# Order of token stores, weight loads and weight splitting in an attention and mixture-of-experts kernel

**Profiler page.** How to read it: one execution, slowest core, us unless ns; L and a number is a source line. 1 busy time by engine, 2 the same in 40 slices (tenths; PEclk the granted TensorE clock), 3 DMA queues, 4 the chain that set the end, 5 groups by cost and what they waited for, 6 DMA issues and landing times. The chain is left out here.

```text
span 779.2 us, 12412 instructions
## 1 busy us (share of the span) xinstructions
PE 606.5 (78%) x4106; PEld 485.4 (62%) x4106; DVE 414.9 (53%) x1016; ACT 292.1 (37%) x691; POOL 279.1 (36%) x253
## 2 busy tenths in 40 slices
PE   3698779999406479699979988899596878999960
PEld 3587679899304356467556746665375767899950
DVE  6428934544285566455745535470473594444426
ACT  3254125555201034334433434256143521555530
POOL 3265667777309100100010000000033765777760
PEclk9989899999857689899989998999878988999995
DMA  8224123353436905450625170500012411333338
GB/s 240 69 83 117 41 68 103 106 173 102 153 122 221 154 2 182 63 82 17 190 37 82 47 189 10 83 1 3 14 51 82 138 29 28 106 105 103 102 98 314
DMA packets 50597, 76.18 MB, mean 98 GB/s; under 512 B 6528, under 2 KB 28896, under 8 KB 50528
## 3 DMA queue, kind: packets, MB, share of 16 engines
q1 hardware_dynamic: 42352, 54.74, 26.8%
q0 software_dynamic: 7808, 20.61, 8.7%
q10 hardware_dynamic: 384, 0.13, 0.1%
HBM read 46.23 MB, written 29.10 MB: 97 GB/s over the span
## 5 line engine op out<-in xcount | busy, mean ns | idle before, releaser
L1533 DVE TENSOR_REDUCE peak<-psum 128x1 f32<-128x128 f32 (+3 forms) x256 | 112.5, 485 | 88.5 <-PE psum L1351 84.2
L1348 PE MATMUL psum<-kx,qx 127*128 127x256 f32 (+2 forms) x256 | 90.1, 411 | 16.0 <-DMA qx<-extended_qk 14.8
L1270 ACT ACTIVATE probs<-psum 128x896 f32<-128x896 f32 x64 | 58.7, 917 | 53.1 <-PE psum L1375 53.0
L451 POOL TENSOR_TENSOR b_wglo<-raw,b_wghi 128x704 fp32r<-128x704 f32 x1 | 1.7, 1684 | 173.9 <-ACT b_wghi L519 173.9
L1372 PE MATMUL psum<-qx,kx 128*128 128x512 f32 (+1 forms) x128 | 45.4, 438 | 22.5 <-DMA qx<-neg_peak 18.9
L1348 PEld LDWEIGHTS psum<-kx,qx 127*128 127x128 f32 x256 | 47.3, 206 | 18.8 <-issue 15.0
L1233 POOL TENSOR_TENSOR x<-x,bo 128x1024 f32<-128x1024 f32 (+1 forms) x4 | 9.4, 2344 | 133.3 <-DVE xt L163 133.2
L114 PE MATMUL psum<-a_eguhi,a_xnlo 128*128 x156 | 48.5, 352 | 3.2 <-issue 1.7
L114 PE MATMUL psum<-b_eguhi,b_xnlo 128*128 x156 | 47.8, 348 | 3.2 <-DVE b_xnlo L931 1.5
L1351 PE MATMUL psum<-mask_b,ident_b 128*128 128x128 bf16 x256 | 50.0, 237 | 0.0
L1401 PE MATMUL psum<-probs,vx 128*32 128x128 f32 (+3 forms) x512 | 39.9, 462 | 1.7 <-DVE peak L1533 1.7
(11 more groups left out here) (352 smaller groups left out, 1848.6 us busy)
## 6 DMA issues: line engine op xcount, KB each, us to landing
extended_qk<-qkhi SPq DMA_DIRECT2D x32, 256.0 KB, 2.3
kx<-extended_qk SPq DMA_DIRECT2D x16, 384.0 KB, 9.0
qx<-extended_qk SPq DMA_DIRECT2D x16, 384.0 KB, 10.9
extended_qk<-qklo SPq DMA_DIRECT2D x16, 256.0 KB, 2.0
raw<-in_wg SPq DMA_DIRECT2D x16, 176.0 KB, 2.4
raw<-in_wu SPq DMA_DIRECT2D x16, 176.0 KB, 2.5
raw<-in_wd SPq DMA_DIRECT2D x16, 176.0 KB
x<-in_x SPq DMA_DIRECT2D x4, 512.0 KB, 6.8
```

Of the source, the lines that this page charges most:

```text
L1270: nc.scalar.activation(pr[:, off[0]:off[2]], psum[:, BANK_EARLY[s % 2]:BANK_EARLY[s % 2] + 2, :] .rearrange("p a c -> p (a c)")[:, 0:off[2 ...
L1348: pe.matmul(psum[:, bank, col:col + keys], qx[u][0:PEAK_ROW, t * UH + j, i * P:(i + 1) * P], kx[u][0:PEAK_ROW, j, 0:keys], start=col == 0, ...
L1533: last = nc.vector.reduce_max(peak[:, at:at + 1], psum[:, ring[m % len(ring)], col:col + (i + 1) * P], AX_X)
```

**Timings so far.**

| | before |
|---|---|
| median of three runs (lowest to highest) | 786.74 us (783.56 to 787.08) |
| the profiled execution, its span | 781.05 us, 779.2 us |
| PE busy | 606.5 us, 78% |
| DVE busy | 414.9 us, 53% |
| ACT busy | 292.1 us, 37% |
| POOL busy | 279.1 us, 36% |
| layer a, first 110 us: a_egulo (one of the two kinds of expert piece) | x8, mean 1705 ns |
| layer a, first 110 us: a_edlo (the other kind) | x8, mean 1594 ns |

**Reference program.**

```python
def ffn(h):                                   # h: 2048 tokens x 256
    scores = sigmoid(h @ gate_w.T)            # 8 experts
    topk_w, topk_idx = top_k(scores, 2)
    topk_w = topk_w / (topk_w.sum(-1) + 1e-20) * 2.5
    shared = silu(h @ shared_wg.T) * (h @ shared_wu.T) @ shared_wd.T      # 352 hidden units
    e = silu(einsum('td,efd->etf', h, exp_wg)) * einsum('td,efd->etf', h, exp_wu)   # 176 hidden units each
    all_out = einsum('etf,edf->etd', e, exp_wd)
    picked = all_out[topk_idx, arange(T)[:, None]]
    return shared + (topk_w[..., None] * picked).sum(1)

x = x + 0.5 * ffn(layernorm(x))
x = x + attention(layernorm(x))               # 16 heads, causal, ALiBi
x = x + 0.5 * ffn(layernorm(x))
```

**Change tried.** SyncE's queue now issues the stores of chunks 1, 2 and 3 behind the loads of pieces 6, 7 and 8; before they stood behind pieces 7, 11 and 15. GpSimd and ScalarE split five pieces instead of three ahead of the shared expert's steps. The other 14 were split two by two after steps 0 to 7, and are now split after steps 0 to 3 (two, three, two, two), 9 (two) and 10 (three). Step 10's splitting stands ahead of the first gather on GpSimd, which is after step 10 too.

```diff
+FIRST_PIECES = 5
+STORE_AFTER = {6: 1, 7: 2, 8: 3}
+SPLIT_AFTER = {0: (5, 6), 1: (7, 8, 9), 2: (10, 11), 3: (12, 13), 9: (14, 15), 10: (16, 17, 18)}
...
         def split_after(n):
 
-            return (3 + 2 * n, 4 + 2 * n) if n < E else ()
+            return SPLIT_AFTER.get(n, ())
...
                 store_tokens(0)
-                load_next = RING
-                for c in range(1, NCH):
-                    for n in range(load_next, min(load_next + 4, PIECES)):
-                        sp.wait_ge(wlo_done, split_upto[n - RING])
-                        load_piece(n, w_loaded[n % RING])
-                    load_next = min(load_next + 4, PIECES)
-                    store_tokens(c)
-                for n in range(load_next, PIECES):
+                for n in range(RING, PIECES):
                     sp.wait_ge(wlo_done, split_upto[n - RING])
                     load_piece(n, w_loaded[n % RING])
+                    if n in STORE_AFTER:
+                        store_tokens(STORE_AFTER[n])
...
-                for n in range(3):
+                for n in range(FIRST_PIECES):
                     split_piece(n)
```

**Estimate beforehand.** The prediction took the chain of waits through VectorE, a store and TensorE as the bound in both feed-forward layers. 8 + 4 - 5 = 7 us a layer, 14 us in two, from 786.7 gave about 773 us, range 765 to 782.

**After the run.** New time over old: 0.9851, so faster.

| | before | after |
|---|---|---|
| median of four runs (lowest to highest) | 786.91 us (783.56 to 787.40) | 771.54 us (769.23 to 773.62) |
| the profiled execution, its span | 781.05 us, 779.2 us | 771.69 us, 769.9 us |

The ratio after to before is 0.9851, with a 95% interval of 0.9807 to 0.9896. The two traces lie only 9.3 us apart (779.2 - 769.9), since the traced execution of before, 781.05 us, was shorter than any of the four timed ones. What follows accounts for those 9.3 us; the other 6 us of the medians' difference lie between executions. No trace here shows them, but the granted clock of the executions does in part: the traced one of before had a mean granted clock of 0.896, while thirteen later executions of the same kernel ran from 780.82 us at 0.898 over 786.47 us at 0.888 to 791.99 us at 0.876.

What follows compares the result with a forecast made beforehand.

Steps and rivals of the forecast that it cites:

- Main cause: SyncE's queue in both feed-forward layers: chunk 1's store goes out once its tokens are normalised, ending TensorE's 7.3 us wait.
- The first term: Early part of each feed-forward layer: TensorE's 7.3 us wait goes, full clock adds perhaps 0.7 us; 8 us gained.
- The second term: Routing, steps 4 to 8: without splitting, operations run at their short times, taking 4 us off TensorE's 6.6 us waits.
- The third term: End of each layer: three splits ahead of the first gather start it 4 to 5.5 us later; 5 us lost.
- The strongest way to the other side: Step 10: piece 18's load holds ScalarE, some 8 us more a layer, routing gains nothing; 797 us; slower: 0.04.

**Why the prediction was right.**

The prediction was 773 us with a range of 765 to 782; 771.54 us was measured. The main cause it named is the one that the runs show, while each of its three terms was mis-sized, and the errors cancel.

Three parts of a feed-forward layer are told apart below: the early part, up to the addition of chunk 0's shared output; the routing, from there to the last slot table; and the end, from there to the third expert block's hidden product. Layers a and b are the first and the second feed-forward layer.

**Main cause: the early store of chunk 1's tokens.** Before, the store stood in SyncE's in-order queue behind the load of piece 7, which waited for the split of piece 3 after step 0. VectorE waited 9.5 us for the token buffer, and TensorE 7.3 us behind it. With the three stores alone moved the kernel took 768.3 us against 786.47 us, the whole gain or more. With the stores left behind the old pieces but five pieces split ahead, so that the same store could leave early, it took 766.75 us; in the two layers 3.1 and 3.5 us of that gain lay in the early part, 2.8 and 2.1 us in the routing. So either edit frees the store, and which of them does it in the full change, which has both, was not separated. With the later splitting alone spread anew and the store as late as before it took 791.34 us.

**The first term, 8 us a layer for the early part.** With the stores alone moved the early part was 5.3 and 7.2 us shorter in the two layers; in the full change only 4.3 and 3.0 us. The prediction had looked at ScalarE's early splits and said that they had slack, and not at GpSimd's. The 0.7 us that it added for TensorE's clock doesn't show: over the early part of layer b the mean granted clock was 0.78 before, 0.77 in the change and 0.79 with the stores alone moved. In the trace of the change, GpSimd's subtractions of pieces 3 and 4 fall together with the normalising: a VectorE operation on 12 numbers a partition took 2.42 us, where it takes 0.76 us with the stores alone moved, and the next one 1.32 us instead of 0.17. The tokens of chunk 1 came 2.8 us later in both layers, and TensorE had a new wait of 2.6 us for them.

The Trainium skill, page "SBUF — State Buffer", section "Who interferes with whom", states that a VectorE instruction with two inputs in SBUF and a GpSimd instruction that reads SBUF exclude each other for the whole instruction. The trace agrees: the two VectorE operations ended at 565.37 and 566.61 us, GpSimd's two subtractions at 565.33 and 566.57 us. The first of the two had begun at 562.95 us, under an earlier subtraction, and waited out that one and the next.

**The second term, 4 us a layer for the routing.** It gained 8.4 and 6.2 us, since nearly the whole of TensorE's waits went: 4.8 and 3.0 us in layer a, 4.4 and 2.2 us in layer b, of which 0.6 us was left in each layer. The rest, 1.2 and 0.2 us, goes with shorter steps and with the clock: over the routing TensorE was granted 0.86 in the mean before, in both layers, and 1.00 and 0.94 in the change. The mechanism was right: an operation that took 1.69 us beside a subtraction took 0.29 us in the change. The prediction had taken off only part of the waits. In the change itself the routing gains more than the early part does; the end takes it back.

**The third term, 5 us a layer lost in front of the gather.** It cost 5.9 and 8.1 us. The three subtractions take 4.2 us, as predicted (4 to 5.5), and the first gather starts 4.1 us later behind step 10's hidden split, in both layers. That split itself came 0.5 and 0.4 us later, counted from the last slot table, and from the gather to the third expert block's hidden product it took 1.3 and 3.5 us longer. The last piece is what the prediction had left out, and TensorE's clock fell in it. In layer b TensorE stood idle for 5.45 us until 644.46 us, and the 12 us from 642 us on were granted 0.54 and 0.50 of full speed, where the kernel before had 1.00. In layer a it stood idle for 5.60 us and was granted 0.69 and 0.50 in the 12 us from 94 us on, but there the kernel before had a stretch of 0.79 too. In layer b the last twelve matmuls of the shared expert's down projection took 2.7 us instead of 1.5 (from the start of the first to the start of the transposes behind them, 645.24 to 647.97 us and 658.10 to 659.59 us). With those three subtractions moved behind two gathers TensorE's wait of 5.5 us for the gather in layer b fell to 1.5 us, a wait of 2.8 us for the last low part came in its place, the end of the layer was 1.5 and 4.6 us shorter and the kernel took 766.72 us. Parts of two traces that run the same code differ by up to 1.9 us, so only the 4.6 us are clear of that.

**The strongest way to the other side** was that piece 18's late load would hold ScalarE in step 10, for some 8 us more a layer. It did hold it, at a smaller price: in layer a VectorE had step 10's hidden product at 85.97 us, ScalarE waited 4.47 us for that load and rounded the product only at 87.50 us, 1.5 us later; in layer b it was 1.5 us too. With GpSimd holding up two operations of VectorE in front of that product (1.56 us instead of 0.47, and 2.32 instead of 0.17), all this together put the end of step 10's hidden split 0.5 and 0.4 us later than before, counted from the last slot table, and that is what it added to the third term.

By the terms: 8 + 4 - 5 = 7 us a layer was predicted; layer a gave 4.3 + 8.4 - 5.9 = 6.8 us and layer b 3.0 + 6.2 - 8.1 = 1.1 us. The traces hold 9.3 us of gain and the medians 15.4 us; that the predicted 14 us lie so near the latter is partly the luck of errors that cancel. Why layer b gained so much less than layer a is shown only in part. The stretch at half clock was longer there, layer a of the kernel before had one of its own in the end, and the routing of layer b took 27.6 us at a mean granted clock of 0.94 here, where the same code took 26.0 us at 1.00 in the trace of the kernel with step 10's subtractions moved. With step 10's subtractions behind the gathers, and all before them the same, layer b gained 7.3 us and layer a 6.4, so the difference need not belong to the change.

So the change as a whole is not shown to be better than its first part (ratios 0.9851, interval 0.9807 to 0.9896, and 0.9786, interval 0.9703 to 0.9869, in two sessions): the spreading of the later splits trades a gain in the routing for a loss in front of the gather, and alone it made the kernel 0.6% slower.

**What to carry to other kernels.**

In an in-order queue of loads and stores, look at what each store stands behind: a store whose data is ready can wait for a semaphore that has nothing to do with it, and the buffer that it should free stops two engines further on. Taking work of GpSimd out of a stretch helps VectorE there only if it doesn't land where VectorE does its smallest operations, or in front of a gather that TensorE waits for. And where TensorE's new wait is long enough for the clock to fall, as 5.45 us was here, count the matmuls behind it at half speed too.

**What the runs showed of the hardware.**

- A tiny VectorE operation can cost as much as GpSimd's large ones. Of two operations with two inputs of 128 x 12 elements one took 2.42 us beside two of GpSimd's subtractions, and the next 1.32 us beside one; with the stores alone moved the latter took 0.17 us, with GpSimd idle. The statistics over x, with one input, weren't held up: four took 1.41 us with GpSimd idle, and twelve 4.00 us with it busy.
- It isn't only operations with two inputs, nor only wide ones. In the trace after, one on a single row of 39 elements with one input took 2.32 us; it ended at 633.27 us, and GpSimd's subtraction beside it at 633.24 us. The same operation took 0.17 us in the trace before, where GpSimd stood idle. A comparison on the same row, with two inputs of 312 elements, took 1.56 us beside GpSimd's work and 0.47 us before.
- GpSimd's own subtractions lengthened in such stretches: 2.60 and 2.48 us before, beside the building of VectorE's index tables, where the same kind took 1.26 to 1.34 us elsewhere in that layer.
- The time of one and the same kernel went with the clock that it was granted. Of thirteen executions of the kernel before, the three shortest (780.82 to 782.52 us) had a mean granted clock of 0.898, the two longest (790.79 and 791.99 us) one of 0.876.
